# State-space output written by channel, in paired 64-column products, with other orders on all engines

## The chip, the cores and the metric

The kernel runs on the 8 cores of one Trainium2 chip. Each core works on one sequence of 512 tokens with 256 channels; all weights are on every core and nothing is exchanged. The metric is the device time of the slowest core in microseconds, the median of three runs. Every core has five engines with queues of their own, which work in the order they are given: TensorE (PE, with its weight loads as PEld), VectorE (DVE), ScalarE (ACT), GpSimd (POOL) and SyncE (SP), which here issues the loads and stores.

## The reference

Four layers follow each other, each ending in a layer norm without weights over the 256 channels (the residual sum is normalized). `P` below is 128.

```python
# 1 linear attention
kvt = cumsum(k * v, axis=tokens) * sqrt(256) / 512
x = norm(x + (q * kvt) @ Wo.T)
# 2 gated feed-forward, hidden 704, integer weights minus 128, scaled per output channel
x = norm(x + down(silu(gate(x)) * up(x)))
# 3 state space (8 heads of 64 channels, 64 states, 2 groups) beside an MLP of 1024
z, xb, B, C, dt = split(hs @ W_in)
state = state * exp(dt * A) + (dt * x) outer B     # token by token
y = C . state + D * x
yg = y * silu(z)
ssm = (yg * rsqrt(mean(yg * yg) + eps) * norm_w) @ W_out
mlp = gelu(hs @ fc1) @ fc2
x = norm(2 * hat + ssm + mlp)
# 4 gated feed-forward, hidden 704, ternary weights
x = norm(x + down(silu(gate(x)) * up(x)))
```

The recurrence is computed in four chunks of 128 tokens. Inside a chunk, the output of a head is a 128x128 matrix of C.B products, each multiplied by the decay between its two tokens, times `dt * x`. What comes from earlier chunks is C times the 64x64 state of the head, times the decay from the chunk's start to the token. The state itself moves once per chunk.

## The kernel before, in words

There is no scheduler. The table `STEPS` gives for each of four engines the order of its steps by hand, as pairs such as `("yi", 2)`; a function of each engine issues the instructions of a step, and semaphores carry what depends on what. The 8 banks of PSUM are handed out in turn, in the order in which TensorE's steps fill them: a step waits until the step eight banks earlier has been read. So the reader of a bank, often VectorE, also holds TensorE back.

A number that is not exact in 16 bits is carried as a high and a low half (`hi`, `lo`); `three` multiplies high by high, high by low and low by high. Weights of the two feed-forward layers are small integers, so their low halves come out as zeros: `restsum` sums their squares, VectorE turns that into a flag (`exact`), and `("branch", f)` loads the flag and jumps, on TensorE alone, to a copy of the steps up to `("join", f)` with or without the products with these low halves. The halves are made by ScalarE (`hi`) and VectorE (`lo`).

The steps of layer 3 that matter here, for a chunk c or a half h of 256 tokens:

- `small` (x, B, dt by token), `bc` (B and C by channel), `z` (gate), `decays` (sums of log decays), `spread` (log decays copied over 128 columns; VectorE's scan at L1087 turns them into the decay matrix `E`), `pairs` (C.B products, two products with 64 rows each, L596; VectorE multiplies them into `E`).
- `yi` (L605): per head `E` is the stationary side and 64 columns of `dt * x` move, which gives y by token. `yx` (L615): C stationary, state moving; VectorE scales it by the decay (L1129) and adds it (L1133). `dx`, on POOL, prepares D * x.
- `ds` (L623): the chunk's own addition to the state; `state` on VectorE.
- `gate` on POOL (L1295): y times silu(z). `turned` (L644): four transposes bring the gated y by channel, ScalarE copies them out (L890) and takes the sum of squares (L888). `wout` (L478) is the output product in 32 bits.

Layer 2 is `up0`, `down0` and layer 4 `up1`, `down1`; `tr`, `hs`, `tq` are transposes of a normalized half. `fc1` and `fc2` are the MLP and fill TensorE between steps of the state space. `k` (L749 on ScalarE), `v`, `q`, `out` are layer 1.

## Time and profile before

| | us |
|---|---|
| median of 3 runs | 144.02 |
| the three runs | 143.11, 144.02, 144.28 |
| span of the profiled execution, slowest core | 141.1 |
| spans of its 8 cores | 139.5 to 141.1 |
| PE busy (share of the span) | 120.2 (85%) |
| DVE busy | 100.9 (72%) |
| ACT busy | 92.6 (66%) |
| POOL busy | 57.5 (41%) |

The page gives the profiled execution by its span, from the first to the last instruction of its slowest core; no other time of that execution is listed, and the three runs are other executions. Its span lies 2.9 us under their median, and a difference in the span is read as a difference in the time.

### The profile page before, as it was taken

Reading aid. Unit: us, or ns where it says so; the run is one execution under the profiler, and the core shown is the slowest. Engines: PE = TensorE matmul, PEld = TensorE weight load, DVE = VectorE, ACT = ScalarE, POOL = GpSimd, SP = SyncE. Lnnn points to the kernel's source line nnn. Section 1 sums busy time; section 2 is a strip of 40 time slices with the busy share of each in tenths; the row PEclk is TensorE's granted clock in tenths of the full one; section 3 lists DMA queues with packets and bytes.
Section 4 is the critical chain, followed back from the end, with each engine's and each line's share of the span. In section 5 each row is a group of like instructions: output and inputs, shape, how many; then the busy total and the mean of one; then the engine's idle time right before and its main releaser. Section 6 shows DMA issues by size and latency. Waiting matters only on the chain.

```text
span 141.1 us, 2534 instructions; the slowest of 8 cores (139.5 to 141.1 us)
## 1 busy us (share of the span) xinstructions
PE 120.2 (85%) x876; PEld 93.3 (66%) x876; DVE 100.9 (72%) x217; ACT 92.6 (66%) x166; POOL 57.5 (41%) x108
## 2 busy tenths in 40 slices
PE   6595958987995599999999999999999999699610
PEld 4384836877784377847578545579899988588400
DVE  0359668939889665969969769799965037499960
ACT  3444687897769559956996989663915502967341
POOL 7200120077168338720299424100067603357681
PEclk9999996899999999999999999999999999999996
DMA  4999999991000000000297000000000000000022
GB/s 110 199 311 325 314 331 216 298 315 52 0 7 0 5 5 2 0 0 0 78 331 225 2 0 0 7 0 0 0 5 0 0 0 5 0 2 0 0 84 74
DMA packets 3983, 11.65 MB, mean 83 GB/s; under 512 B 512, under 2 KB 2048, under 8 KB 3584
## 3 DMA queue, kind: packets, MB, share of 16 engines
q1 hardware_dynamic: 3968, 11.44, 26.7%
q8 instruction: 10, 0.16, 0.4%
q14 instruction: 5, 0.04, 0.1%
HBM read 10.92 MB, written 0.52 MB: 81 GB/s over the span
## 4 chain that ended last, share of the span: by engine, by line
PE 62%; ACT 9%; DMA 7%; DVE 7%; POOL 4%; issue 4%; SPq 4%; POOLq 0%; DVEq 0%
PE bank L427 37%; DMA stage_a<-in_up0b 7%; PE bank L478 7%; PE bank L605 5%; PE bank L596 3%; PE bank L615 2%; PE bank L623 2%; PE bank L587 2%; DVE hsl L910 1%; ACT xn L793 1%; SPq L369 1%; ACT ffn_w L710 1%; PE bank L644 1%; POOL rs_ffn L1207 1%; ACT hat L799 1%
## 5 line engine op out<-in xcount | busy, mean ns | idle before, releaser
L1221 POOL TENSOR_TENSOR hl<-h,hh 128x256 f16<-128x256 f32 x20 | 16.3, 823 | 12.1 <-ACT hh L784 12.1
L768 ACT ACTIVATE sg<-bank,cols 128x256 f32<-128x256 f32 x20 | 9.3, 470 | 7.5 <-PE bank L427 7.4
L427 PE MATMUL bank<-th,ffn_w 128*128 128x256 f16 x60 | 12.3, 284 | 1.7 <-issue 1.3
L999 DVE SCALAR_TENSOR_TENSOR h<-bank,cols,sg 128x256 f32<-128x256 f32 (+1 forms) x24 | 11.1, 478 | 3.6 <-ACT sg L768 3.5
L1295 POOL TENSOR_TENSOR yy<-yy,zs 128x512 f32<-128x512 f32 x4 | 5.4, 1344 | 15.2 <-DVE yy L1133 15.2
L427 PE MATMUL bank<-tl,ffn_w 128*128 128x256 f16 x44 | 10.9, 279 | 0.0
L427 PE MATMUL bank<-fc_hi,ffn_w 128*128 128x256 f16 x64 | 10.8, 272 | 0.0
L427 PE MATMUL bank<-th,up_hi 128*128 128x256 f16 x44 | 9.9, 273 | 0.2 <-DVE tl L910 0.2
L427 PE MATMUL bank<-tl,up_hi 128*128 128x256 f16 x44 | 9.9, 273 | 0.0
L427 PE MATMUL bank<-early,attn_w 128*128 128x256 f16 x72 | 8.2, 273 | 1.7 <-DVE early L910 1.7
L1203 POOL TENSOR_SCALAR ve_attn<-mv_attn 128x2 f32<-128x2 f32 x2 | 0.5, 234 | 22.4 <-DVE mv_attn L958 22.4
L1087 DVE TENSOR_TENSOR_SCAN decay<-bank,entries 128x512 f32<-128x512 f32 x8 | 9.3, 1206 | 0.0
L784 ACT CAST hh<-h 128x256 f16<-128x256 f32 x20 | 7.7, 400 | 2.0 <-DVE h L999 1.9
L427 PEld LDWEIGHTS bank<-early,attn_w 128*128 128x128 f16 x72 | 7.0, 98 | 3.1 <-DVE early L910 2.2
L427 PE MATMUL bank<-fc_lo,ffn_w 128*128 128x256 f16 x32 | 8.7, 272 | 0.0
L605 PEld LDWEIGHTS bank<-early,decay 128*128 128x128 f32 x64 | 7.6, 192 | 1.0 <-issue 0.8
L427 PEld LDWEIGHTS bank<-th,ffn_w 128*128 128x128 f16 x60 | 6.1, 102 | 3.0 <-issue 2.0
L867 ACT ACTIVATE early<-bank,cols 128x512 f32<-128x512 f32 x8 | 5.5, 684 | 3.9 <-PE bank L427 2.6
L605 PE MATMUL bank<-early,decay 128*128 128x64 f32 x64 | 7.7, 273 | 0.0
L478 PE MATMUL bank<-wo,early 128*128 128x256 f32 x16 | 5.0, 463 | 3.1 <-DVE early L945 3.1
L478 PE MATMUL bank<-wout,attn_w 128*128 128x256 f32 x32 | 7.3, 381 | 0.0
L910 DVE TENSOR_TENSOR tl<-bank,th 128x512 f16<-128x512 f32 x4 | 2.8, 690 | 5.7 <-ACT th L754 5.7
(209 smaller groups left out, 372.1 us busy)
## 6 DMA issues: line engine op xcount, KB each, us to landing
stage_c<-in_dn SPq DMA_DIRECT2D x2, 768.0 KB, 10.9
stage_a<-in_up SPq DMA_DIRECT2D x1, 1408.0 KB, 7.7
stage_b<-in_fc SPq DMA_DIRECT2D x1, 1024.0 KB, 18.6
stage_a<-in_fc SPq DMA_DIRECT2D x1, 1024.0 KB, 7.7
stage_a<-in_up0b SPq DMA_DIRECT2D x1, 896.0 KB, 10.2
decay<-in_wssm SPq DMA_DIRECT2D x1, 776.0 KB, 14.1
early<-in_xt SPq DMA_DIRECT2D x2, 256.0 KB, 5.4
stage_a<-in_up0a SPq DMA_DIRECT2D x1, 512.0 KB, 7.0
```

The costliest lines, as they stand in the source:

```text
L427: op = mm(dst, left, right, start=first and n == 0, stop=last and n == len(pairs) - 1, skip_group_check=True)
L478: last = mm(dst[:, j * D:(j + 1) * D], act32[:, k, tile_tokens(i)], direct[w][:, k, :], start=k == 0 and j == 0, stop=k == nk - 1, skip_gr ...
L596: ready(mm(dst[:], bc32[part, 0, tile_tokens(c)], bc32[part, 1:, tile_tokens(c)], start=True, stop=True), name)
L605: last = mm(dst[:, h * HD:(h + 1) * HD], E[:, c, h, :], xdt[:, c % 2, h, :], start=True, stop=True)
L768: nc.scalar.activation(sg[:, q % 3, :], src[:, 0:HT], ACT.Silu, scale=scale[:, 2 * p:2 * p + 1]).then_inc(f["sg"], 1)
L784: nc.scalar.copy(hh[:, p, tokens(h)], h32[:, q % 3, :]).then_inc(f["hh"], 1)
L867: nc.scalar.activation(gl32[:, t % 2, :], src[:], ACT.Gelu_apprx_tanh, bias=col["fc1b"][:, t:t + 1], scale=1 / WS).then_inc(gl_done, 1)
L910: return v.tensor_tensor(out_, src, high, ALU.subtract)
L999: v.scalar_tensor_tensor(out=h32[p0:P, q % 3, :], in0=src[p0:P, c0:c0 + HT], scalar=scale[p0:P, t:t + 1], in1=sg[p0:P, q % 3, :], op0=ALU. ...
L1087: v.tensor_tensor_scan(E[:, c, g * GH:(g + 1) * GH, :].rearrange("p h t -> p (h t)"), src[:], entries[:], 0.0, ALU.mult, ALU.add).then_inc ...
L1221: g.tensor_tensor(hl[:, p, tokens(h)], h32[:, q % 3, :], hh[:, p, tokens(h)], ALU.subtract).then_inc(f["hl"], 1)
L1295: g.tensor_tensor(yy[:, c, :], yy[:, c, :], zs[:, c, :], ALU.mult).then_inc(yg_done, 1)
```

## The change

The output of the state space is now made by channel. For each head, `dt * x` (64 columns) is the stationary side and `E` (128 columns) moves, so the result has 64 partitions: even heads go to partitions 0 to 63 of a bank and odd heads to 64 to 127. The part from earlier chunks goes into the same bank: the state is stationary (128 rows by 64 columns) and moves `fromstart`, which is C already multiplied by the decay from the chunk's start. That decay comes from a second scan on VectorE over the same `spread` bank (64 partitions per group, two more scans per chunk from chunk 1 on) and one multiplication per chunk on POOL (`cf`). VectorE's scaling and second addition (L1129, L1133), `turned` and its copies are gone. `z` is made by channel too, `x` is transposed once per half (`xturn`, four transposes, one copy), and the sum of squares goes another way: ScalarE squares, POOL folds 512 to 128 columns in two additions (`fold`), and `squares` multiplies with a column of ones on TensorE. `ds` becomes two products of 64 columns. `small` has two copies on ScalarE where it had one.

All four orders are new. The first flag is now read in layer 3, after the steps whose products it would leave out, so these are all issued; the second is read after `("up1", 0, 1)`. Three steps `warm` are added: 9, 12 and 3 products with zeros or with the identity, whose results nobody reads, ahead of `k` 0, `tr` 0 and `up1` 0,4.

```diff
@@ STEPS, TensorE
-        ("k", 0), ("v", 0), ("q", 0), ("out", 0), ("k", 1), ("v", 1), ("q", 1), ("tr", 0), ("out", 1), ("up0", 0, 0),
-        ("up0", 0, 1), ("up0", 0, 2), ("up0", 0, 3), ("restsum", 0), ("branch", 0), ("up0", 0, 4), ("up0", 0, 5),
...
+        ("warm", "k0", 9), ("k", 0), ("v", 0), ("q", 0), ("out", 0), ("k", 1), ("v", 1), ("q", 1),
+        ("warm", "tr0", 12), ("tr", 0), ("out", 1), ("up0", 0, 0), ("up0", 0, 1), ("up0", 0, 2), ("up0", 0, 3),
...
@@ STEPS, ScalarE
-        ("rest", "up0a"), ("hi", "up0b"), ("k", 1), ("xa", 0), ("hi", "dn0"), ("tr", 0), ("hi", "wssm"), ("hi", "wz"),
...
+        ("rest", "up0a"), ("k", 1), ("hi", "up0b"), ("xa", 0), ("tr", 0), ("hi", "dn0"), ("up0", 0, 0),
...
@@ TensorE
-            def within(c):
...
-                for h in range(NH):
-                    last = mm(dst[:, h * HD:(h + 1) * HD], E[:, c, h, :], xdt[:, c % 2, h, :], start=True, stop=True)
...
-                for j in range(GH):
-                    last = mm(d4[:, :, j, :], bc32[:, 1 + j, tile_tokens(c)], st[:, (c - 1) % 2, :, j, :], start=j == 0,
-                              stop=j == GH - 1, skip_group_check=True)
...
+            def output(c):
+
+                dst = fill(f"y{c}")
+
+                def head(h):
+                    part = slice(h % 2 * HD, h % 2 * HD + HD)
+                    return dst[part, h // 2 * P:(h // 2 + 1) * P]
+
+                if c:
+                    pe.wait_ge(st_done, c)
+                    pe.wait_ge(cf_done, c)
+                    for h in range(NH):
+                        mm(head(h), st[:, (c - 1) % 2, h // GH, h % GH, :], fromstart[:, c - 1, h % GH, :], start=h < 2,
+                           stop=False, skip_group_check=True)
                 pe.wait_ge(xdt_done, c + 1)
                 pe.wait_ge(W_done, (c + 1) * NG)
                 for h in range(NH):
+                    last = mm(head(h), xdt[:, c % 2, h, :], E[:, c, h, :], start=not c and h < 2, stop=True,
+                              skip_group_check=True)
+                ready(last, f"y{c}")
...
-                ready(mm(dst[:], xbn[:, c, DXB:2 * DXB], xw.rearrange("p h d -> p (h d)"), start=True, stop=True),
-                      f"ds{c}")
+                for g in range(NG):
+                    part, heads = slice(g * HD, (g + 1) * HD), slice(g * GH * HD, (g + 1) * GH * HD)
+                    last = mm(dst[part, heads], bn[:, c, g * HD:(g + 1) * HD],
+                              xw.rearrange("p h d -> p (h d)")[:, heads], start=True, stop=True)
+                ready(last, f"ds{c}")
...
+            def square_sums(h):
+                dst = fill(f"squares{h}")
+                pe.wait_ge(sqs_done, TPH * (h + 1))
+                for j, i in enumerate(tiles(h)):
+                    last = mm(dst[:, j:j + 1], sqs[:, i, :], allone[:, 0:1], start=True, stop=True)
+                ready(last, f"squares{h}")
...
@@ VectorE
+                    if c:
+                        if g == 0:
+                            dve.wait_ge(firsts_done, NG * (c // TPH + 1))
+                        part = slice(g * HD, (g + 1) * HD)
+                        v.tensor_tensor_scan(fromstart[part, c - 1].rearrange("p j t -> p (j t)"), src[part, :],
+                                             firsts[part, c % 2].rearrange("p j t -> p (j t)"), 0.0, ALU.mult,
+                                             ALU.add).then_inc(F_done, 1)
...
-                    v.tensor_tensor(s3, s3, decs[:, hc, 0, cc, :].unsqueeze(2).to_broadcast([P, NH, HD]),
-                                    ALU.mult).then_inc(yb_done, 1)
...
+                v.tensor_tensor(y, src[:], y, ALU.add).then_inc(y_done, 1)
...
@@ GpSimd
+            def c_from_start(c):
+                pool.wait_ge(F_done, NG * c)
+                pool.wait_ge(bc_done, 3 * (c // TPH + 1))
+                f = fromstart[:, c - 1]
+                g.tensor_tensor(f, f, bc32[:, 1:, tile_tokens(c)], ALU.mult).then_inc(cf_done, 1)
...
+            def fold_squares(c):
+                pool.wait_ge(sq_done, c + 1)
+                of = sq[:, c % 2, :]
+                g.tensor_tensor(of[:, 0:2 * P], of[:, 0:2 * P], of[:, 2 * P:], ALU.add).then_inc(half_sum, 1)
+                pool.wait_ge(half_sum, c + 1)
+                g.tensor_tensor(sqs[:, c, :], of[:, 0:P], of[:, P:2 * P], ALU.add).then_inc(sqs_done, 1)
```

TensorE at the first flag, before: the flag's sum (three products with `rest`), the load of the flag and the jump stand inside layer 2. `th` and `tl` are the halves of the activation, `ffn0_w` the weights of layer 2 in both halves.

```order
L427 MATMUL bank4<-th,ffn0_w 128x256
L673 MATMUL bank5<-rest,allone 128x1 x3
L693 TENSOR_LOAD exact0
L693 ISA x2
L694 COMPARE_AND_BRANCH
L427 MATMUL bank6<-th,ffn0_w 128x256
```

And in the changed kernel, where they stand in layer 3, behind the products of `bc` 1,1 and ahead of the transposes `xturn` 1:

```order
L643 MATMUL bank6<-early,bn 64x256 x2
L439 MATMUL bank7<-hsh,wssm_hi 128x256
...
L439 MATMUL bank7<-hsh,wssm_lo 128x256
L724 TENSOR_LOAD exact0
L724 ISA x2
L725 COMPARE_AND_BRANCH
L653 MATMUL bank0<-ident,hat 128x128 x4
```

What moved: the steps from `up0` 0,4 to `down0` 1 have 100 products behind the jump where the flag holds, and 152 in the changed kernel.

TensorE at the end of layer 3, before: the last products of `fc2` 1, the transposes of chunk 3 (`yy`), those of the half 0 of layer 4 (`xa`), the second flag's sum, `wout` 1, the jump, layer 4.

```order
L427 MATMUL bank2<-fc2_hi,ffn0_w 128x256
L644 MATMUL bank3<-ident,yy 128x128 x4
L486 MATMUL bank4<-ident,xa 128x128 x4
L673 MATMUL bank5<-rest,allone 128x1 x2
L478 MATMUL bank6<-wout,attn_w 128x256 x8
L693 TENSOR_LOAD exact1
L693 ISA x2
L694 COMPARE_AND_BRANCH
L427 MATMUL bank7<-th,up1_hi 128x256
```

In the changed kernel:

```order
L439 MATMUL bank7<-fc2_hi,ffn0_w 128x256
L498 MATMUL bank0<-ident,xa 128x128 x4
L660 MATMUL bank1<-allone,hl 128x1 x2
L490 MATMUL bank2<-wout,attn_w 128x256 x8
L703 MATMUL bank3<-rest,allone 128x1 x2
L439 MATMUL bank4<-th,up1_hi 128x256
...
L439 MATMUL bank5<-th,up1_lo 128x256
L724 TENSOR_LOAD exact1
```

What moved: the transposes of chunk 3 are gone, `squares` 1 stands ahead of `wout` 1, and two steps of `up1` run with their low halves before the second flag is read.

VectorE around the chunks 1 and 2, before (`decay` is `E`, `ffn_w` the low half of the MLP's activation):

```order
L1087 SCALAR_TENSOR_TENSOR decay<-bank,entries 128x512 x2
L910 TENSOR_TENSOR ffn_w<-early,ffn_w 128x512
L1124 TENSOR_TENSOR yy<-bank,yy 128x512
L1129 TENSOR_TENSOR bank<-bank,decs 128x512
L1133 TENSOR_TENSOR yy<-bank,yy 128x512
```

In the changed kernel (`hh` holds `fromstart`; the scans print under the name of their form):

```order
L1138 SCALAR_TENSOR_TENSOR decay<-bank,entries 128x512
L1144 SCALAR_TENSOR_TENSOR hh<-bank,firsts 64x512
L1138 SCALAR_TENSOR_TENSOR decay<-bank,entries 128x512
L1144 SCALAR_TENSOR_TENSOR hh<-bank,firsts 64x512
L969 SCALAR_TENSOR_TENSOR dn_lo<-stage_c,dn_hi 128x512
L961 TENSOR_TENSOR ffn_w<-early,ffn_w 128x512
```

What moved: each chunk from 1 on has four scans where it had two, and one addition where it had a scaling and two additions.

## Rows read from the trace of the kernel before

**Rows 1.** The page: busy time of each engine, share of the span, instructions.

```profile
PE 120.2 (85%) x876; PEld 93.3 (66%) x876; DVE 100.9 (72%) x217; ACT 92.6 (66%) x166; POOL 57.5 (41%) x108
```

**Rows 2.** All cores: span, mean granted TensorE clock; the slowest and the quickest.

```profile
core 0: 141.1 us, clock 0.979
...
core 6: 139.5 us, clock 0.986
```

**Rows 3.** Windows, core 0: busy us and instructions of each engine, PE clock, DMA.

```profile
20.00:25.00 5.00, 3.59 (x15) 2.55 (x14) 4.39 (x8) 4.01 (x4) 0.00 (x0) 0.76 1.00 251
24.70:48.80 24.10, 19.09 (x163) 15.87 (x160) 19.12 (x42) 19.87 (x38) 12.01 (x18) 0.97 0.30 99
48.80:116.40 67.60, 67.54 (x468) 50.67 (x469) 50.74 (x100) 46.18 (x82) 27.52 (x41) 1.00 0.11 34
65.00:105.00 40.00, 40.00 (x267) 28.94 (x265) 34.46 (x55) 30.23 (x45) 14.67 (x15) 1.00 0.18 57
116.40:123.25 6.85, 5.45 (x48) 4.46 (x47) 3.98 (x12) 4.14 (x11) 2.46 (x6) 1.00 0.01 2
```

**Rows 4.** Chain that ended last: start us, us, what; xN counts its instructions.

```profile
21.77 2.98 PE bank L478 x8
24.75 5.90 PE bank L427 x48
...
31.41 1.15 issue
...
62.30 1.06 PE bank L596 x4
...
76.48 1.73 PE bank L605 x16
78.21 0.44 PE bank L644 x4
78.65 2.59 PE bank L427 x12
...
83.70 0.86 PE bank L623 x2
...
92.76 3.45 PE bank L478 x16
...
103.19 0.89 PE bank L615 x8
...
106.26 5.24 PE bank L427 x48
...
112.37 0.34 PE bank L673 x4
```

**Rows 5.** Timeline of TensorE before the first output projection ends.

```profile
14.80 4.09 PE L427 MATMUL bank<-early,attn_w 128*128 128x256 f16 x36
```

**Rows 6.** Timeline of ScalarE, the same stretch.

```profile
16.33 1.79 ACT L710 ACTIVATE ffn_w<-stage_a,zero_point 128x1792 f16<-128x1792 int32 x1 [1.09 <-DMA stage_a<-in_up0b]
18.03 0.58 ACT L749 ACTIVATE early<-bank 128x512 f32<-128x512 f32 x1
```

**Rows 7.** VectorE by line and shape, 48.8 to 116.4 us: busy, mean ns | idle before.

```profile
L1087 DVE TENSOR_TENSOR_SCAN decay<-bank,entries 128x512 f32<-128x512 f32 x8 | 9.3, 1206 | 0.0
L910 DVE TENSOR_TENSOR ffn_w<-early,ffn_w 128x512 f16<-128x512 f32 x8 | 5.4, 698 | 0.0
...
L1133 DVE TENSOR_TENSOR yy<-bank,yy 128x512 f32<-128x512 f32 x3 | 2.1, 692 | 0.1
L1129 DVE TENSOR_TENSOR bank<-bank,decs 128x512 f32<-128x512 f32 x3 | 2.1, 690 | 0.0
```

**Rows 8.** Timeline of VectorE: one operation, twice.

```profile
48.06 0.69 DVE L910 TENSOR_TENSOR hsl<-xn,hsh 128x512 f16<-128x512 f32 x1 [1.28 <-ACT xn L793]
...
56.76 1.36 DVE L910 TENSOR_TENSOR hsl<-xn,hsh 128x512 f16<-128x512 f32 x1 [1.45 <-ACT xn L793]
```

**Rows 9.** Timeline of POOL over the second of them.

```profile
56.52 2.49 POOL L1269 TENSOR_TENSOR early<-xbn,dt 128x512 f32<-128x512 f32 x2
```

More of the change, by code:

```diff
@@ L103 @@
     "pe": [
[9 rows of a table removed]
-        ("turned", 2), ("fc2", 1), ("turned", 3), ("tq", 0), ("restsum", 1), ("wout", 1), ("branch", 1),
[3 rows of a table removed]
[8 rows of a table added]
+        ("pairs", 2), ("spread", 3), ("pairs", 3), ("fc1", 5), ("wout", 0), ("fc1", 6), ("squares", 0), ("fc1", 7),
[4 rows of a table added]
     ],
@@ L119 @@
         ("hi", "wk"), ("split", 0), ("hi", "wv"), ("hi", "wq"), ("k", 0), ("hi", "up0a"), ("split", 1),
[10 rows of a table removed]
-        ("fc1", 7), ("rest", "up1"), ("rest", "dn1"), ("x2", 1), ("ynorm", 0), ("turned", 2), ("turned", 3),
[4 rows of a table removed]
-        ("last", 3),
[11 rows of a table added]
+        ("square", 2), ("rest", "up1"), ("square", 3), ("ynorm", 0), ("tq", 0), ("squares", 1), ("rest", "dn1"),
[3 rows of a table added]
+        ("uph1", 1, 4), ("uph1", 1, 5), ("up1", 1, 5), ("last", 0), ("last", 1), ("last", 2), ("last", 3),
     ],
@@ L678, in _ @@
                      "down0": down("0"), "hs": hs, "small": small, "bc": b_and_c, "decays": decays, "spread": spread,
-                     "pairs": pairs, "yi": within, "yx": across, "ds": state, "fc1": fc1, "z": gate, "turned": turned, "fc2": fc2, "wout": wout,
+                     "pairs": pairs, "y": output, "ds": state, "xturn": x_turn, "squares": square_sums,
+                     "fc1": fc1, "z": gate, "fc2": fc2, "wout": wout,
                      "tq": y_turn, "up1": up("1"), "down1": down("1")}
@@ L895, in _ @@
                     "hs": hs, "x2": x2_norm, "last": last_norm, "ynorm": y_norm, "hat": hat_norm, "xa": attn_norm,
-                    "small": small, "bc": b_and_c, "dte": step_sizes, "dt": step_logs, "decays": decays, "step": steps_out, "fc1": fc1, "z": gate, "silu": silu, "turned": turned, "tq": turn("tq", qh_done), "up1": up("1"),
+                    "small": small, "bc": b_and_c, "dte": step_sizes, "dt": step_logs, "decays": decays, "step": steps_out, "fc1": fc1, "z": gate, "silu": silu,
+                    "xturn": x_turned, "square": square, "squares": mean_squares, "tq": turn("tq", qh_done), "up1": up("1"),
                     "uph1": up_high("1")})
```

232 lines of the change are left out of this document (127 added, 105 removed), and 79 rows, old and new, of the table STEPS.

## The prediction

> **What bounds the kernel now.** I read the page first: TensorE is busy 85% of the span, VectorE 72%, ScalarE 66% [rows 1]. An average says little, so the windows by stage come next [rows 3]. From 48.8 to 116.4 us, the state space with its MLP, TensorE is busy 67.5 of 67.6 us, so there a product less is time less, as long as nobody else is late. In the middle of it, from 65 to 105, VectorE is busy 34.5 of 40 us: it is the engine that could be late. From 24.7 to 48.8, layer 2, no engine is full: TensorE 19.1, ScalarE 19.9 and VectorE 19.1 of 24.1 us. TensorE leaves 5.0 us there, a part of it at the flag (1.15 us of "issue" in the chain, [rows 4]). From 116.4 to 123.25, the last norm of layer 3, TensorE is busy 5.45 of 6.85 us.
>
> The cores tell one thing more [rows 2]: core 0 ended at 141.1 us with a mean clock of 0.979, core 6 at 139.5 with 0.986. In the window from 20 to 25 us core 0 has 0.76 [rows 3], that is, about half of it at 1.2 GHz instead of 2.4, after TensorE had waited. Four products of the output projection took 2.98 us there; eight took 3.45 us later, so four take 1.73 at the upper level [rows 4].
>
> The sum goes against the span of 141.1 us; the median of the runs, 144.02, stands 2.9 above it, and what changes the span is taken off the median.
>
> **Step 1, up to layer 2: 2.0 us less.** The copy of the second half's k stands at 18.03 because ScalarE first makes the high half of `up0b`, 1.79 us from 16.33 on [rows 6]. The change puts k ahead. What then holds v is its own product: the 36 products from 14.80 on take 4.09 us, so k is there at 16.2, v at 17.5 and q at 18.9 [rows 5]. Before, the output projection began at 21.77, 3.16 us after k's copy ended at 18.61; the same 3.1 us from 17.5 give 20.6. TensorE agrees: 18.9, then 12 products with zeros at 0.109 us (48 take 5.24, [rows 4]), 1.3 us, then four transposes at 0.44: 20.65. The zeros delay the transposes by half a microsecond, which lies under the wait for the projection; they are also what keeps the clock up here, so the projection takes 1.73. Layer 2 begins at 22.5 to 22.8 instead of 24.75. The nine products ahead of the first k lie in its wait for the loads and cost nothing; if that wait were gone they would cost 1.0 us.
>
> **Step 2, layer 2: 0.5 us of the 2.0 lost.** The late flag issues 52 products that were left out: 4+2+20+2 in `up0` and 12 for each half of `down0`. At 0.109 us they are 5.7 us. TensorE's work there becomes 19.1 + 5.7 - 0.7 for the slow clock (48 products took 5.90 us from 24.75 on and 5.24 later, [rows 4]) - 0.5 for the flag's sum = 23.6 us. The 5.0 us of idle time is the cover, and with it the 1.15 us at the flag that nothing replaces. ScalarE has its 19.9 us as before. From 22.7 on, 23.6 us of products end at 46.3; I add 1.0 us for waits that no order removes (the end of this layer goes TensorE, ScalarE, POOL, TensorE in turn), so layer 3 begins at 47.3 and not at 48.8. The step's own bounds are 0 and 5.0 us of wait.
>
> **Step 3, layer 3 on TensorE: 3.4 us less.** Taken away: four `yi` at 1.73 (the page's x16 are eight products of two passes each), three `yx` at 0.89, four `turned` at 0.44, three `ds` at 0.86 and the second flag's sum, 0.34, which moves behind `wout` 1: 14.3 us [rows 4].
>
> Added: the output by channel is 8 products for chunk 0 and 16 for each of the others, 56. One has 128 moving columns in 32 bits, as a product of `yx` has: 0.89/4 = 0.22 us. The trace has no two products side by side on different columns of the array. The nearest row is `pairs`, two products on different rows of it: L596 takes 1.06 us for both [rows 4], where one of 512 columns takes 0.86 (L623), so they run together and 0.2 us goes to the change of the array's form and back. One bound is 56 x 0.22 = 12.3 us, nothing together; the other 6.2 us. I take the second, since it is what the row with split products shows, and 0.2 us for each of four visits: 7.0 us. `ds` is two products of half the columns: 0.43 together and 0.2, three times, 1.9 us against 3 x (0.86 + 0.2) = 3.2. Two `xturn` are 0.9, two `squares` 0.34 each at most, 0.7, the first flag's sum half again the second's, 0.5: 11.0 us in all, so 3.3 to 3.4 us less. `z` by channel has twice the products at half the columns: 12 of 512 take 2.59 us and 24 of 256 take 2.62, nothing. Neither jump stalls: the products ahead of it are queued, as they were at the second flag, ahead of which TensorE has 0.06 idle us in 67.6 [rows 3].
>
> On column tiles the Trainium skill (TensorE: Matmul & The Clock Gate, "Why this matters for your kernels") gives 2.38 times for three of them, 0.79 of the ideal; by that, as an estimate, two give 1.59 times and the 12.3 us would become 7.7 instead of 6.2, 1.5 us more in the sum. The same skill (TensorEngine Tiling (Array Packing), "Key Properties") says that changing the tiling mode drains the engine; the trace agrees, with the 0.2 us at L596.
>
> **Step 4, the others in layer 3: 0.5 us lost.** VectorE gains six scans at 1.2 us, 7.2, and loses six operations at 0.69, 4.1 [rows 7]. The 64 partitions of a new scan don't shorten it, I take it, since its 512 columns are the same; a half as long would be the lower bound, 3.6. So 50.7 us of work become 53.8, in 64.2 us instead of 67.6. Between 65 and 105 it is closer: 34.5 + 3.1 us must fit into some 37 us, and they do only because about 3 us of weight halves (`lo` of `fc2` and of `fc1`) now come before the first scan. POOL gains three `cf` at 1.0 to 1.25 [rows 9] and four folds, each under 1.25 together, some 8 us on 27.5 of 67.6 [rows 3]. The 0.5 us is for banks that VectorE frees late; no row prices that, and its bounds are zero and the first rival below.
>
> **Step 5, the end: 0.2 us lost.** The eight products of `up1` with low halves and the flag's sum fall into TensorE's 1.4 idle us of the last window (0.9 + 0.34, [rows 3]); three products with the identity behind `tq` 1 cost 0.33 at most; one small operation of VectorE on the way to the norm 0.14. Some of it waits anyway. From there on the work is the same.
>
> Sum: -2.0 + 0.5 - 3.4 + 0.5 + 0.2 = **-4.2 us**, a span of 136.9 and a time of **139.8 us**.
>
> **The rivals.**
>
> *VectorE becomes the bound in layer 3* (18%). For: the tight sum of step 4, and that VectorE can be slowed by POOL. The same subtraction took 0.69 us at 48.06 and 1.36 at 56.76, where POOL worked from 56.52 to 59.01 [rows 8, 9]. POOL has 8 us more now, in the stretch with eight such subtractions of the MLP. Four of them so stretched cost 2.7 us: 142.5 us. Against: before, these eight took 0.70 in the mean [rows 7], with POOL busy 14.7 of 40 us [rows 3]. The skill (SBUF — State Buffer, "SBUF: two separate sides") calls this an exclusive lock, held for a whole instruction; the trace agrees in that the time doubles instead of growing a little.
>
> *Layer 2 does not hide the 52 products* (13%). TensorE waited 5.0 us there because its steps wait in order for ScalarE and POOL. If those waits stay, they come on top: 4.2 us more than in step 2, 144.0 us, no change. It decides if ScalarE, at 82% of that stage before, is what the products wait for, and not the other way round.
>
> *The paired products do not run together* (12%), the one that ends slower. Its place is the 56 products of `y` and the six of `ds`: 6.2 us more for the first and 1.3 for the second, 7.5 us. Against a gain of 4.2 that gives 147.3 us. The break-even is where 56 products take 10.4 us, 0.19 each. For: a pair on columns needs two sets of weights through the same rows, and no row shows that; L605 took 0.216 us for only 64 columns, so loading 128 by 128 weights in two passes was its limit, and half the weights loaded one after the other would be as slow. Against: `pairs`.
>
> The rest, 57%, is the forecast with its sizes: 138.0 to 141.4 us.
>
> **Numbers.** The range is 138.0 to 144.0: it leaves out the slow rival and a little on both sides. One per cent, what a measurement of this kernel can tell, is 1.4 us. Faster than 142.6: the forecast, half of the first rival and a third of the second, 0.70; within 1%: 0.18; slower than 145.5: 0.12.
>
> **What would show it.** Step 1: the first product with `ffn0_w` on TensorE near 22.7 us and no window at half clock before it. Step 2: the first product with `wssm` near 47.3, TensorE busy over 23 us between. Step 3: 16 products of `y` in about 1.9 us on the chain; 3.5 us would be the slow rival. Step 4: little idle time of TensorE between 65 and 105 that VectorE ended; the subtractions at L961 near 0.7 us in the mean. Step 5: 7 us from the end of `wout` 1 to the first product of the second half of layer 4. The forecast is wrong if any of these moves by over 1.5 us.

## The result and the profile after

The changed kernel was measured in two sets of runs. The first gave 137.40 and 137.76 us (137.6) beside 143.11 to 144.28 for the kernel before; the second gave 137.87, 138.03 and 138.07 beside 144.03 to 144.50, a ratio of 0.9567 (95% interval 0.9543 to 0.9591). The 138.0 us of the second set are what the experiments below are compared with, 6.0 us less than the 144.02 of the kernel before. The forecast was 139.8 us, with a range of 138.0 to 144.0; the first set lies 0.2 to 0.6 us under the range and the second at its lower end. In part of the runs of most kernels here two or more cores have a mean granted clock of 0.80 to 0.87; the times below are those of the other runs (where one time is given, there was one such run), and where such a run had to be used, only its undisturbed cores are read.

The page of the changed kernel (from the second set), and its slowest and quickest core:

```profile
PE 123.3 (91%) x1014; PEld 97.9 (72%) x1014; DVE 103.7 (76%) x218; ACT 92.7 (68%) x170; POOL 67.6 (50%) x114
```

```profile
core 5: 136.1 us, clock 0.992
...
core 7: 135.1 us, clock 0.996
```

TensorE has 3.1 us more work than before [rows 1] and ends 5 us sooner, at 91% busy instead of 85%. The cores lie 1.0 us apart; they were 1.6 apart [rows 2].

Windows of core 5 (columns as in [rows 3]), cut at the first product with `ffn0_w`, the first with `wssm`, the end of `wout` 1 and the first product of the second half of layer 4; in the middle the 65 to 105 us of [rows 3]:

```profile
22.96:48.17 25.21, 24.61 (x216) 20.79 (x214) 21.57 (x43) 22.56 (x41) 11.89 (x18) 1.00 0.37 109
48.17:111.48 63.31, 63.31 (x521) 47.71 (x520) 52.86 (x102) 45.38 (x86) 36.38 (x48) 1.00 0.12 36
65.00:105.00 40.00, 40.00 (x331) 27.79 (x329) 36.01 (x55) 28.27 (x43) 25.60 (x30) 1.00 0.01 1
111.48:118.50 7.02, 7.02 (x64) 6.04 (x65) 4.36 (x13) 4.31 (x11) 2.26 (x6) 1.00 0.01 2
```

Layer 2 lasts 25.2 us and layer 3 63.3, and in layer 3 TensorE has no idle time at all. Pieces of the chain that ended last on that core (start us, us, what):

```profile
19.37 1.31 PE bank L510 x12
...
21.16 1.98 PE bank L490 x8
...
47.55 0.76 PE bank L703 x6
...
63.92 0.58 PE bank L643 x4
...
68.90 1.02 PE bank L633 x16
...
75.13 1.02 PE bank L628 x16
76.16 0.88 PE bank L633 x16
...
107.92 3.58 PE bank L490 x16
```

From top to bottom: the 12 zeros; `out` 1, which now begins 0.6 us before its time in [rows 4]; the first flag's sum, still in layer 2; a `ds`; the 8 products of `y` 0 and the 8 and 8 of `y` 1, 1.02 and 1.90 us; `wout` 1. VectorE by line and shape (columns as in [rows 7]), 48.17 to 111.48 us:

```profile
L1138 DVE TENSOR_TENSOR_SCAN decay<-bank,entries 128x512 f32<-128x512 f32 x8 | 9.5, 1203 | 0.0
L1144 DVE TENSOR_TENSOR_SCAN hh<-bank,firsts 64x512 f32<-64x512 f32 x6 | 7.2, 1207 | 0.1
L961 DVE TENSOR_TENSOR ffn_w<-early,ffn_w 128x512 f16<-128x512 f32 x8 | 5.9, 756 | 0.0
```

The new scans (L1144) have 64 partitions and take what those with 128 take.

### The profile page after: what moved, and what is told of

Same layout as the page of the kernel before. It is cut to its first block, busy times and chain, and to the rows that moved or that the text cites. A ratio compares the mean times of both kernels' runs of the same rounds, so it can differ in the third digit from the quotient of the medians.

```text
span 155.9 us, 2819 instructions; the slowest of 8 cores (135.3 to 155.9 us)
## 1 busy us (share of the span) xinstructions
PE 145.5 (93%) x1014; PEld 110.5 (71%) x1014; DVE 105.5 (68%) x218; ACT 94.0 (60%) x170; POOL 66.4 (43%) x114
## 4 chain that ended last, share of the span: by engine, by line
PE 87%; DVE 3%; DMA 3%; POOL 2%; issue 1%; ACT 1%; SPq 0%; POOLq 0%; DVEq 0%
PE bank L439 59%; PE bank L490 8%; PE bank L613 3%; DMA early<-in_xt 3%; PE bank L604 3%; PE bank L633 3%; PE bank L628 2%; PE bank L498 2%; PE bank L510 1%; PE bank L643 1%; PE bank L593 1%; POOL rs_ffn L1261 1%; PE bank L703 1%; DVE early L990 1%; PE bank L653 1%
## 5 line engine op out<-in xcount | busy, mean ns | idle before, releaser
L439 PE MATMUL bank<-th,ffn_w 128*128 128x256 f16 x88 | 17.9, 305 | 0.0
L439 PE MATMUL bank<-tl,ffn_w 128*128 128x256 f16 x44 | 13.4, 305 | 0.0
L439 PE MATMUL bank<-fc_hi,ffn_w 128*128 128x256 f16 x64 | 12.9, 305 | 0.0
L439 PE MATMUL bank<-tl,up_hi 128*128 128x256 f16 x44 | 12.1, 305 | 0.0
L439 PE MATMUL bank<-th,up_hi 128*128 128x256 f16 x44 | 12.1, 305 | 0.0
L439 PEld LDWEIGHTS bank<-th,ffn_w 128*128 128x128 f16 x88 | 9.6, 109 | 2.1
L1353 POOL TENSOR_TENSOR attn_w<-yy,zs 128x512 f32<-128x512 f32 x4 | 5.6, 1388 | 7.2 <-DVE yy L1188 7.2
L439 PEld LDWEIGHTS bank<-fc_hi,ffn_w 128*128 128x128 f16 x64 | 6.9, 108 | 1.8 <-issue 0.4
L490 PEld LDWEIGHTS bank<-wout,attn_w 128*128 128x128 f32 x32 | 7.0, 223 | 1.3 <-issue 0.2
L439 PE MATMUL bank<-ffn_w,hh 128*128 128x256 f16 x40 | 8.0, 305 | 0.0
```

Of the source, the lines that this page charges most:

```text
L439: op = mm(dst, left, right, start=first and n == 0, stop=last and n == len(pairs) - 1, skip_group_check=True)
L490: last = mm(dst[:, j * D:(j + 1) * D], act32[:, k, tile_tokens(i)], direct[w][:, k, :], start=k == 0 and j == 0, stop=k == nk - 1, skip_gr ...
L1353: g.tensor_tensor(ygt[:, :, tile_tokens(c)], yy[:, c], zs[:, :, tile_tokens(c)], ALU.mult).then_inc(yg_done, 1)
```

## The experiments

My theory after the result: TensorE's work in its order sets the time of layer 3, the paired products do run together, and in layers 1 and 2 the gain comes from full clock and from a flag that nobody waits for. Its rivals: VectorE is the bound; the pairing is not what shortens `y`; the zeros make the early gain; the 52 products of layer 2 are paid in full.

**Once more, unchanged (a0_again).** 

> The changed kernel itself, as the reference of this call. Expected: 137.6 us, 6 us under the kernel before; spans of undisturbed cores 135 to 136.5 us. If the kernel before has spans of about 142 here at 144 us, then the profiled execution of before (141.1) was a quick one, and 1 us of the missed 2 us is in the base and not in a step.

Measured: 137.87 to 138.07, as above. The kernel before took 144.03 to 144.50 us in this set, and the slowest cores of those runs had spans of 142.3 to 142.8. The profiled execution, with 141.1, was a quick one.

**Even heads first (e1_halves).**

```diff
-                for h in range(NH):
+                for h in (*range(0, NH, 2), *range(1, NH, 2)):
```

> The output products of a chunk are issued for heads 0, 2, 4, 6 and then 1, 3, 5, 7, in place of 0 to 7: same products, but neighbours in the queue use the same 64 columns of the array. Theory (neighbours on different columns run together, and TensorE sets the time in layer 3): each of the 7 groups of eight goes from 0.87 to about 1.75 us less one overlap at the middle, 56 products at 0.2 instead of 0.11 us, so +4.5 to +6 us on the changed kernel's 137.6. Rival 1 (they never run together or the loads limit them): no change, and a group of 16 takes 1.9 us as before. Rival 2 (TensorE has slack in layer 3): the groups get longer but the time moves by under 2 us.

Measured: 140.34 us, 2.3 more than the changed kernel; between the theory (4.5 to 6) and the first rival (nothing). Its chain, core 0:

```profile
75.16 1.18 PE bank L628 x13
76.35 0.06 PE bank L633
76.40 0.05 PE bank L628
...
76.67 0.99 PE bank L633 x13
```

The 16 products from 75.16 to 77.66 take 2.50 us in place of 1.90. In the middle, where the last odd heads of L628 meet the first even ones of L633, the records alternate at 0.05 and 0.06 us: pairs also form between two groups. So the run shows that the order matters, but not what the pairing is worth in full.

**All heads on one side (e5_one_side).**

```diff
-                    part = slice(h % 2 * HD, h % 2 * HD + HD)
+                    part = slice(0, HD)
```

The output of the odd heads now lands where that of the even heads belongs. Number, size and order of the instructions are the same.

> The changed kernel with every head's output product on columns 0 to 63 of the array, none on 64 to 127 (the output of odd heads lands where that of even heads belongs; number, size and order of instructions are as in the changed kernel). Theory A, pairs of column halves run at once and TensorE sets the time: the 56 products of y go one after the other at 0.22 us, a group of 8 takes 1.7 instead of 1.02 and one of 16 some 3.5 instead of 1.9, so the kernel is 5.5 to 6.5 us slower: 143.5 to 144.5 us. It is then as slow as the kernel before, so that the pairing is worth more than the whole gain. Rival B, the products run one after the other in the changed kernel too and the small times of the rows come from 64 columns of weights loading faster: the same time as the changed kernel, 138.0. With even heads first (e1_halves, 2.4 us slower) about half of the pairing was still there, and this run should be clearly slower than that.

Measured: 144.27 us, 6.2 more; the chain of a core at full clock:

```profile
75.94 1.89 PE bank L628 x16
77.83 1.75 PE bank L633 x16
```

3.64 us for what took 1.90, and layer 3 lasts 69.4 us (48.11 to 117.50) instead of 63.3, with TensorE still busy all of it. The same 56 products with nothing beside them cost more than the kernel's whole gain: theory A. The prediction's slow rival had priced `y` at 6.2 us too, and 1.3 for `ds`, which stayed paired here.

**The new scans twice (e4_scan_twice).**

```diff
+                        for done in (zp_done, F_done):
                             v.tensor_tensor_scan(...).then_inc(done, 1)
```

VectorE also waits for the first of the two before it starts the second.

> Each of the six new scans on VectorE is done twice, 7.3 us more work for VectorE in layer 3, nothing else. Theory (VectorE, 52.7 of 63.2 us busy and 36.1 of 40 in the middle, has little slack): the slack of the middle, 3.9 us, takes a part and +2 to +4 us come out. Rival (VectorE is far from the path, the orders give it room): under +1 us.

Measured: 145.17, 145.46 and 146.03 us, 7.4 more for 7.3 us of VectorE's work; beyond the theory's 2 to 4. Not all of that is the wait for VectorE. Cores at full clock end at 140.9 to 142.2 us, 6.1 later in the mean than those of the changed kernel. The slowest ones, which end at 142.9 to 144.2, have a mean clock of 0.966 to 0.981 (one of them, core 5, had 0.92 between 60 and 105 us, where TensorE now waits). Core 4, at full clock, layer 3, its middle, and TensorE's groups with their idle time and what ended it:

```profile
47.60:117.00 69.40, 64.34 (x519) 47.56 (x519) 60.54 (x108) 45.34 (x86) 36.02 (x48) 1.00 0.12 33
60.00:105.00 45.00, 39.94 (x306) 26.76 (x304) 43.50 (x64) 27.76 (x45) 23.43 (x29) 1.00 0.02 6
```

```profile
L604 PE MATMUL bank<-ident,step 128*128 128x128 f32 x24 | 3.4, 279 | 1.4 <-DVE yy L1191 1.4
...
L628 PE MATMUL bank<-hh,st 128*64 128x128 f32 x32 | 2.2, 279 | 1.8 <-DVE hh L1145 1.8
...
L643 PE MATMUL bank<-early,bn 128*64 128x256 f32 x12 | 2.0, 404 | 1.7 <-DVE hh L1145 1.7
```

VectorE is busy 43.5 of 45 us, TensorE idles 5.1 us, nearly all of it ahead of `y`, `ds` and `spread`, and layer 3 lasts 69.4 us instead of 63.3.

**The new scans a quarter as wide (e8_half_scans).**

```diff
-                        v.tensor_tensor_scan(fromstart[part, c - 1].rearrange(...), src[part, :], ...
+                        v.tensor_tensor_scan(fromstart[part, c - 1, 0], src[part, 0:P], ...
```

> The changed kernel with each of the six new scans over the first head of its group only, 128 of 512 columns (the decays from the start of a chunk are left out for the other heads): VectorE does some 5 us less in layer 3, TensorE the same. Theory A, TensorE's 63.3 us of work in 63.3 set layer 3: 137.7 to 138.1 us, nothing gained. Rival B, VectorE ends the waits there as well, and e4_scan_twice, where 7.3 us more of it came out whole, shows the same slope below: 134 to 136 us.

Measured on undisturbed cores: spans of 135.2 to 136.4 us, 135.9 in the mean; those of the changed kernel have 134.8 to 136.5, 135.6 in the mean. Core 4, layer 3, and the scans:

```profile
47.88:111.41 63.53, 63.52 (x520) 47.48 (x519) 50.15 (x102) 45.49 (x86) 36.09 (x48) 1.00 0.11 36
```

```profile
L1144 DVE TENSOR_TENSOR_SCAN hh<-bank,firsts 64x128 f32<-64x128 f32 x6 | 2.4, 408 | 0.1
```

The scans take 4.8 us less and VectorE 2.7 (some of its other operations grew longer, such as four that make weight halves, from 686 to 966 ns), and layer 3 lasts 63.5 us, as before the edit: theory A. With the run before it: TensorE sets layer 3 of the changed kernel, and VectorE is so close behind that of 7.3 us of work added to it at this place 6.1 come out in layer 3.

**Layer 2 without the 52 products, no flag asked (e2_lean).** The steps of layer 2 from `up0` 0,4 on are issued as behind a jump.

```diff
+                    if len(arg) == 1 or arg >= (0, 4):
+                        skipped.update(EXACT[0])
+                    step(*arg)
+                    skipped.clear()
```

> The 52 products with the zero low halves in layer 2 (from up0 0,4 to down0 1) are left out without asking any flag; the result is the same for these weights. Theory (with the late flag TensorE is full in layer 2, 24.6 of 25.2 us, but ScalarE with 22.6 of 25.2 is right behind): 5.7 us of products go, the stage shortens by 1 to 2.5 us, 135 to 136.5 us. Rival 1 (TensorE alone sets this stage): -5.5 us, 132. Rival 2 (the products were hidden, as the prediction had it): under 0.6 us.

Measured: 138.28 us, no gain. Core 0:

```profile
22.90:47.10 24.20, 19.29 (x163) 15.35 (x161) 21.14 (x42) 22.11 (x41) 11.86 (x18) 1.00 0.33 108
40.00:45.00 5.00, 2.58 (x20) 1.87 (x20) 4.15 (x8) 4.95 (x11) 4.33 (x6) 1.00 0.00 2
45.00:50.00 5.00, 4.43 (x27) 3.27 (x28) 4.27 (x12) 3.93 (x8) 0.19 (x1) 0.75 0.00 0
```

TensorE works 19.3 us instead of 24.6, but layer 2 lasts 24.2 instead of 25.2: ScalarE's 22.1 us are the next bound, so the 52 products (5.7 us) cost 1.0. And that 1.0 us does not reach the end: the clock is lowered from 45 to 50 us (0.75), behind a window in which TensorE was busy 2.6 of 5.

**The same with 12 products ahead of `hs` 0 (e9_lean_zeros).**

```diff
-        ("hs", 0), ("down0", 1)
+        ("warm", "hs0", 12), ("hs", 0), ("down0", 1)
```

> The changed kernel with the 52 products of layer 2 left out without a flag, as in e2_lean (138.3 us; first wssm at 47.1 us, but half clock from 47.5 to 51 us), and 12 products with zeros put ahead of hs 0, where TensorE idles 2.4 us in e2_lean. Theory A, e2_lean lost to the clock what it gained in layer 2: with the zeros no window after 45 us is at half clock and the 1.0 us stays gained: 137.0 to 137.4 us. Rival B, the 52 products are hidden altogether and the early start of layer 3 is given back by VectorE, which has some 1.5 us to spare there: 138.0 to 138.4 us at full clock.

Measured: 137.94 to 138.50 us. The windows from 45 to 50 us of core 0 and of core 6:

```profile
45.00:50.00 5.00, 4.68 (x42) 3.94 (x41) 4.28 (x14) 3.82 (x8) 0.19 (x1) 1.00 0.01 3
```

```profile
45.00:50.00 5.00, 4.68 (x27) 3.38 (x28) 4.14 (x12) 3.69 (x8) 0.10 (x1) 0.70 0.01 3
```

Same work, same 4.68 us busy; one core keeps its clock and one loses it. Cores that keep it end at 134.4 to 135.4 us, 0.7 earlier than in the changed kernel, those that lose it at 136.1 to 136.7, and the slowest counts. So the 12 products kept the clock on some cores only, and what picks them no record shows. Theory A held in part, and for the cores at full clock alone: in the mean layer 3 begins 1.0 us earlier on them than on the cores of the changed kernel, and they end 0.7 earlier. The time itself lies near the 138.0 to 138.4 us of rival B.

**Without the 24 zeros (e3_no_zeros).**

```diff
-        ("warm", "k0", 9), ("k", 0), ("v", 0), ("q", 0), ("out", 0), ("k", 1), ("v", 1), ("q", 1),
-        ("warm", "tr0", 12), ("tr", 0), ...
+        ("k", 0), ("v", 0), ("q", 0), ("out", 0), ("k", 1), ("v", 1), ("q", 1),
+        ("tr", 0), ...
```

> The changed kernel without its 24 products with zeros (9 ahead of k 0, 12 ahead of tr 0, 3 ahead of up1 0 4). Theory A, zeros hold the clock: without the 12 the idle stretch ahead of the transposes opens again (before: 1.1 us busy of 2.5 between 20.0 and 22.5), TensorE falls to half clock behind it on some or all cores, as on core 0 of before (0.51 in 22.5 to 25), and the first product with ffn0_w comes at 23.9 to 24.5 instead of 22.9: 139.0 to 139.8 us. Rival B, the zeros only fill idle time and the new order of the vector engines' work alone brought layer 2 forward: the transposes may even begin up to 0.5 us earlier, 137.5 to 138.2 us, and no core shows half clock between 20 and 25 us.

Measured: 138.12 to 139.93, median 139.0; 1.0 us more. The place was wrong, though: no core lost time or clock between the transposes and layer 2 (granted clock 1.00 from 15 to 35 us on all eight). From the first product with `wo` to the first with `ffn0_w` it takes 9.5 us on all eight cores, as with the zeros. What varies is when `wo` begins: 12.4 to 15.8 us, and with zeros 12.7 to 13.5. TensorE's timeline on core 3, first without the zeros and then with them, and a window of core 6 without:

```profile
7.49 6.94 PE L439 MATMUL bank<-early,attn_w 128*128 128x256 f16 x36 [1.93 <-DVE early L961]
```

```profile
5.35 1.19 PE L510 MATMUL bank<-hh 128*128 128x256 f16 x9
6.37 1.47 PE L439 MATMUL bank<-early,attn_w 128*128 128x256 f16 x12
8.65 2.88 PE L439 MATMUL bank<-early,attn_w 128*128 128x256 f16 x24 [0.80 <-DVE attn_w L969]
```

```profile
10.00:12.50 2.50, 2.50 (x14) 1.80 (x13) 0.58 (x1) 1.57 (x2) 0.00 (x0) 0.51 0.95 289
```

Without the zeros core 3 has 1.93 idle us and then needs 6.94 us for the 36 products of k, v and q; with 9 zeros (1.19 us) ahead of them they take 1.47 + 2.88. On cores 2, 6 and 7 they take 5.39, 5.77 and 5.77 us without the zeros. With them every core needs 4.1 to 4.35, also one whose k begins as late as 7.70 us. Cores 6 and 7 show the clock for such a stretch, 0.51 and 0.50. Cores 2 and 3 show 1.00 in the same windows, so on these two half clock is read from the length of the products alone. Theory A, at another place than I had put it.

**The first 9 zeros alone (e11_only_first_zeros).** The 12 and the 3 are taken out.

> The changed kernel with the 9 products with zeros ahead of k 0 alone; the 12 ahead of tr 0 and the 3 ahead of up1 0 4 are gone. In the traces the stretch from the first product with wo to the first with ffn0_w takes 9.5 us on every core with the zeros and without them (before: 9.5 to 11.7), while the first product with wo comes between 12.7 and 13.5 us with the zeros and between 12.4 and 15.8 without. Theory A, only the 9 matter: first ffn0_w product at 22.2 to 23.0 us on all cores, 137.7 to 138.3 us, as the changed kernel. Theory B, the 12 matter too: 138.5 to 139.3 us, with cores over 23.5.

Measured: 137.78 and 138.18 us, first `ffn0_w` products from 22.3 to 23.3: theory A. In the changed kernel the 12 and the 3 do nothing that the time shows, and the clock from 15 to 35 us is 1.00 on every core without them.

**The zeros in the kernel before; the first 9 in it (e7_before_zeros, e13_before_first_zeros).** Two runs, `("warm", "k0", 9)` and in the first also `("warm", "tr0", 12)` put into its table.

> The kernel before with the zeros alone: 9 products ahead of k 0 and 12 ahead of tr 0, nothing reordered. Theory A, the first step of the change was won by order and zeros each for a part: the 9 take away the late start of some cores (first wo product at 13.5 at the latest instead of 14.8), the stretch from there to the first ffn0_w product stays at 9.5 to 11.5 us since the orders of the vector engines stay: 143.3 to 144.2 us, at most 0.7 less than before. Theory B, the zeros are the whole of it: the first ffn0_w product at 23 us on all cores and 142.3 to 142.8 us.

> The kernel before with 9 products with zeros ahead of k 0 and nothing else. In e7_before_zeros, with 12 more ahead of tr 0, the time was 147.4 to 149.2 us, and TensorE went to half clock behind the flag's read. Theory A, the earlier start of layer 2 does it, since the flag's sum is ready no sooner and TensorE waits longer for it: the 9 alone do the same, 146.5 to 149 us. Theory B, the 12 do it (the work at tr 0 changes what the clock does later): 143.3 to 144.3 us, as expected of zeros that only take away late starts.

Measured: with both 147.39 to 149.18 us, 3.6 more than before (ratio 1.0251, 1.0189 to 1.0313); with the 9 alone 143.78 and 144.28, as before. Neither theory of the first run foresaw a loss. TensorE in it, core 0, at the flag, and a window:

```profile
29.44 0.80 PE L673 MATMUL bank<-rest,allone 128*128 128x1 f32 x6 [0.55 <-ACT decay L740]
31.58 0.27 PE L427 MATMUL bank<-th,ffn_w 128*128 128x256 f16 x1 [1.34 <-issue]
```

```profile
30.00:35.00 5.00, 3.66 (x24) 3.04 (x24) 4.15 (x8) 4.18 (x11) 3.69 (x5) 0.75 0.47 166
```

It waits for the flag's sum and for its read, and is at half clock for part of 30 to 40 us. The kernel before waits as long for the read (1.34 us on core 0) and keeps full clock there on seven of its eight cores. Its core 1 does not:

```profile
30.00:35.00 5.00, 3.66 (x20) 2.92 (x20) 3.66 (x7) 3.58 (x10) 3.09 (x5) 0.68 0.43 167
```

The clocks of all cores show what moved. From 20 to 25 us two cores of the kernel before are lowered (0.74 and 0.76) and five of the run with the 9 alone (0.66 to 0.80). All seven have full clock behind the flag. With the 12 no core is lowered from 20 to 25, and all eight are from 30 to 35 (0.61 to 0.83); their layer 2 lasts 26.4 to 28.9 us instead of 23.6 to 25.6. So the 12 do hold the clock where the prediction put them, in the order of before, and every core then loses it at the flag, at a higher price. Why there is open. In the changed kernel, which reads no flag in layer 2, they do neither.

**The kernel before with its flag read late (e6_before_late_flag).**

```diff
-        ("up0", 0, 3), ("restsum", 0), ("branch", 0), ("up0", 0, 4)
+        ("up0", 0, 3), ("up0", 0, 4)
...
-        ("down0", 1), ("join", 0), ("small", 0)
+        ("down0", 1), ("restsum", 0), ("branch", 0), ("join", 0), ("small", 0)
```

On VectorE the test of the flag moves too, behind the statistics of layer 2.

> The kernel before with only its first flag moved: the sum, the copy for the flag and the branch stand behind down0 1 instead of behind up0 0 3, so the 52 products of layer 2 that it left out are issued. Theory A, idle time of TensorE in layer 2 hides most of them: 5.0 us idle of 24.1 there, 0.3 to 1.5 us slower, 144.3 to 145.5 us, with the first wssm product at 49 to 50 us on core 0. Rival B, the waits stay and the products come on top of them: 5.7 less 1.0 us for the flag's sum and its wait, 4 to 4.7 us slower, 148 to 148.8 us. If the clock matters more than the products (half clock on core 0 from 22.5 to 25), part of it may come back: below 144.3 us would say so.

Measured: 150.67 and 150.90 us, 6.7 more; beyond both theories. Core 0, layer 2, and the product behind the read:

```profile
24.07:54.12 30.05, 24.91 (x215) 20.74 (x215) 22.16 (x49) 20.61 (x39) 11.88 (x21) 0.96 0.25 80
50.00:55.00 5.00, 1.95 (x13) 1.45 (x13) 2.83 (x9) 0.00 (x0) 1.64 (x6) 0.69 0.00 2
```

```profile
54.12 0.38 PE L427 MATMUL bank<-wssm_hi,hsh 128*128 128x264 f16 x1 [3.05 <-issue]
```

TensorE has 5.8 us more work in layer 2, and the layer lasts 5.8 us longer, with 5.1 us of idle time as before. These are not the same waits, though, so rival B is right in part only. Before, 1.34 us of 5.0 were the flag's read and 3.7 the other waits; now the read takes 3.05 and the others 2.1. So 1.6 us of the products filled old waits and 4.2 came on top. Less the 1.3 that the old read cost, that is 2.8 us for the layer without the new read, between the two theories. Behind the read the clock is lowered and layer 3 lasts 2.0 us longer (69.6).

**The changed kernel with its flag read at once (e14_flag_at_once).**

```diff
-        ("down0", 1), ("restsum", 0), ("small", 0)
+        ("down0", 1), ("restsum", 0), ("branch", 0), ("join", 0), ("small", 0)
@@ VectorE
-        ("small", 0), ("exact", 0)
+        ("exact", 0), ("small", 0)
```

> The changed kernel with its first flag read right behind its sum at the end of layer 2, ahead of small 0, and not 40 steps later; it jumps over nothing in both. Theory A, the read stalls TensorE for the sum's way through VectorE and the load, 3.05 us in e6_before_late_flag, and the clock falls behind it as it did there: 141.5 to 144 us. Theory B, layer 3 has waits for hs and its halves at this place that hide the read: 138.0 to 139.0 us.

Measured: 144.35 us, 6.3 more, for a jump over nothing. Core 0, the flag's sum and the product behind the read on TensorE, the test on VectorE, and a window:

```profile
46.54 0.83 PE L703 MATMUL bank<-rest,allone 128*128 128x1 f32 x6
51.14 0.38 PE L439 MATMUL bank<-wssm_hi,hsh 128*128 128x264 f16 x1 [3.77 <-issue]
```

```profile
49.77 0.11 DVE L1212 TENSOR_SCALAR exact<-bank 1x1 int32<-1x1 f32 x1
```

```profile
50.00:55.00 5.00, 3.86 (x18) 2.64 (x19) 0.51 (x4) 1.20 (x5) 1.23 (x4) 0.50 0.00 0
```

3.77 us idle, and then 0.50 of the clock. Theory A, and 0.35 us above its range. The idle time has two parts: 2.4 us in which the test stands behind other work of VectorE's order, and 1.3 from the end of the test to the next product. In the kernel before the test runs at once, behind a sum that ends at 31.23, and the product comes 1.15 us after it:

```profile
31.25 0.16 DVE exact L1157
31.41 1.15 issue
```

So most of the price of a read right behind its sum is the place of the test in VectorE's order; no run put the test first there.

**The flag where it still saves products (e10_flag_mid).** Sum behind `up0` 1,0, read behind `down0` 0, 12 products ahead of `hs` 0; the 12 ahead of `tr` 0 are gone.

> The changed kernel with its first flag summed behind up0 1 0 and read behind down0 0, so that the low products of up0 1,1 to 1,5 are left out by the jump again, and 12 products (of the identity with itself) ahead of hs 0 where TensorE then idles; the 12 ahead of tr 0 are gone. Theory A, layer 2 ends a little earlier because TensorE is no longer full and ScalarE sets its end: layer 3 from 47.3 instead of 48.1 us, 137.3 to 137.8 us. Theory B, the read of the flag stands in TensorE's queue and waits for VectorE, as in e6_before_late_flag, where it cost over 2 us: 138.5 to 140 us. Theory C, half clock from 45 us on on some cores takes the gain back: 138.0 to 138.4.

Measured: 145.09 and 145.84 us. Core 0, the sum:

```profile
36.81 1.41 PE L703 MATMUL bank<-rest,allone 128*128 128x1 f32 x6 [4.21 <-ACT decay L771]
```

I had put the sum ahead of its input: ScalarE's square of `dn0` came 4.21 us later, and the granted clock was 0.62 from 35 to 40 us and 0.70 in the five behind. Layer 3 begins at 55.45 us instead of 48.1. Slower than theory B, and by another wait than the one it names.

**No first flag (e12_no_first_flag).** Its squares on ScalarE, its sum, test and jump are gone, as are the 12 zeros; the result is the same.

```diff
-EXACT = (("up0a", "up0b", "dn0"), ("up1", "dn1"))
+EXACT = ((), ("up1", "dn1"))
```

> The changed kernel without the first flag: its three sums of squares on ScalarE, its sum on TensorE, its test on VectorE and its jump are gone, and so are the 12 products ahead of tr 0. Nothing that is computed changes, since all products with low halves of layer 2 are issued in the changed kernel too. Theory A, TensorE is full in layer 2 (24.6 of 25.2 us) and ScalarE's 2 to 3 us there are not what it waits for: TensorE has 0.5 us less, 137.3 to 137.8 us. Theory B, ScalarE's sums hold up its evictions, which hold up TensorE: 136.5 to 137.3 us. Theory C, nothing comes of it: 137.8 to 138.2 us.

Measured: 137.45 to 137.82 us in five runs, median 137.75, ratio to before 0.9565 (0.9524 to 0.9605), next to 0.9567 for the changed kernel. Core 0, layer 2:

```profile
22.30:47.20 24.90, 23.99 (x210) 20.09 (x208) 21.15 (x42) 19.68 (x37) 11.88 (x18) 1.00 0.41 118
```

TensorE has 0.6 us less and layer 2 is 0.3 shorter. The time is in the range of theory A, but the 0.3 us in the medians are less than the intervals, so theory C is not excluded; the simpler kernel is at least no slower.

## Why the prediction was right and wrong

*The base, the step that failed.* Of the span the prediction says that "what changes the span is taken off the median". That took 4.2 us from 144.02, and carried along the 2.9 us between that median and the span of 141.1. Nothing showed that a span of 141.1 goes with a time of 144.0, and it does not. In 25 runs of the kernel before, the time lies 1.67 to 1.77 us over the span of that run's slowest core; the slowest core of a run is 142.4 us in the mean, and the profiled execution was a quick one. So 1.2 us of the 2.9 were not a fixed distance but a slow core that the profile did not have. About 0.6 us of this is a gain that the sum had no term for: the slowest core lay 1.2 us over the mean of the eight in those 25 runs, and lies 0.3 to 0.6 over it in the changed kernel. Without the zeros (e3_no_zeros) it lies 0.7 to 1.7 over it. In the kernel before, the 9 alone bring it to 0.6 and 0.9, but the time stays. With 1.7 in place of 2.9 the same sum gives 138.6, inside the range and 0.6 from the 138.0 measured.

*Step 1: -2.0 forecast, -1.6 measured* (here and below core 0 of the kernel before against core 5 of the changed one). Layer 2 begins at 22.96 us for 22.7 forecast; before, its first product is at 24.54 (the 24.75 of the prediction is where the chain has it). The reason was half wrong. The 9 zeros, which were to cost and bring nothing, keep the clock up under k, v and q. The 12, which were to hold the clock behind them, do nothing in the changed order, where it holds without them. The 9.5 us from `wo` to layer 2 on every core, before up to 11.7, come from the orders: e3_no_zeros has them without any zeros, and the run of the kernel before with the 9 has 9.8 to 12.5.

*Step 2: +0.5 forecast, +0.9 measured.* The idle time does cover most of the 52 products: 5.7 us of them cost 1.0 in this stage (e2_lean). TensorE's work was 24.6 us for 23.6 forecast, its waits 0.6 for 1.0. Of the 1.0 us of work, 0.7 is the first flag's sum: the prediction took it out of this stage and priced it, at 0.5, in step 3, but it stands ahead of the first product with `wssm`. With the sum counted where it stands, the forecast for step 2 was +1.0, which is what came. The price also hangs on the orders. In that of before 4.2 us of the same products came on top (e6_before_late_flag), so the rival that layer 2 does not hide them (13%), wrong here, was near the truth there; and the flag is free only where other work lies between its sum and its read.

*Step 3: -3.4 forecast, and step 4: +0.5; -4.3 measured for both, -2.9 forecast* (-3.4 with the flag's sum left in step 2). Pairing was the right call. 8 products take 1.02 us with the change of form and 0.88 without, 0.11 each; four visits sum to 6.7 for 7.0 forecast. The change of form costs 0.15 for 0.2 forecast. `ds` takes 0.43 to 0.58 for 0.63. By the estimate from the Trainium skill (TensorE: Matmul & The Clock Gate, "Why this matters for your kernels"), 1.59 times for two column tiles, 56 products would take 7.7 us. Here they take 6.7 with their changes of form, and 16 of them 1.90 us against 3.64 in the one-sided run, 1.92 times; the measurement decides. What was removed comes to 14.8 us of the chain (forecast 14.3). What was added comes to 9.9: `y` 6.7, `ds` 1.6, `xturn` 0.9, `squares` 0.7; forecast 11.0, or 10.5 without the flag's sum. The 0.6 us between this difference and the 4.3 measured the prediction had left out: work behind divided products is slower at its start. The 48 products of `fc2` behind `y` take 5.35 us beside 5.24 [rows 4], and `spread` behind `pairs` 1.02 beside 0.87. That neither jump stalls came true, but not for the reason given, the products queued ahead of it: they are there in e14_flag_at_once too. VectorE's test of the first flag ends at 51.2 us, and TensorE comes to its read at 65.9.

*Step 4, the term of the sum that was missed.* The 0.5 us for banks freed late, which no row priced, did not come: TensorE is busy 63.31 of 63.31 us. The scans take 1.21 us with half the partitions, as forecast, and VectorE is at 52.9 us, 0.9 under the forecast. The subtractions at L961 went from 698 to 756 ns in the mean [rows 7], not to double. So the rival of VectorE as the bound (18%) was wrong for this kernel and near: in e4_scan_twice, with 7.3 us more for VectorE, it comes true. POOL slowing VectorE, which the rival counted on, shows in those 58 ns at most.

*Step 5: +0.2 forecast, -0.1 measured.* From the end of `wout` 1 to the second half of layer 4 it takes 7.0 us, as the prediction said, with TensorE busy throughout; the way from there to the end is 0.3 us shorter, and why is not shown.

*The rival that pairs do not run together* (12%) is refuted by the 0.88 us of L633 and by e5_one_side.

In all: -4.2 us forecast and -5.0 measured from core to core, and a base 1.2 us too high; 139.8 less 0.8 and 1.2 is 137.8, beside 138.0. Of the errors in the steps, 0.9 us is a gain of steps 3 and 4 that was forecast too small, 0.4 a gain of step 1 forecast too large, and 0.3 lies in step 5; the place of the flag's sum moves 0.5 between steps 2 and 3 and changes nothing in the total.

## What to carry to other kernels

A difference read from one profiled execution should not be taken off a time of other executions before it is known how the slowest core of that profile stands to theirs; here this was 1.2 us, the largest single error. A flag that an engine reads for itself costs nothing that the trace shows if other work lies between its sum and its read. Right behind its sum it costs 1.3 us of idle time where the other engine tests it at once, and 3.1 and 3.8 us with a lowered clock behind where the test has to wait its turn. Where nothing depends on the flag any more, take it out. Outputs of 64 columns should be issued in turn for the left and the right half of the array, not half after half.

## What I had not expected of the hardware

Two 32-bit products of 64 columns side by side run at full overlap: 16 in 1.90 us against 3.64 on one side. Products whose halves are not neighbours in the queue still overlap where two groups meet.

Idle time of TensorE is paid behind it: after 1.9 idle us at 5.5 to 7.5 the 36 products of k, v and q took 6.94 us instead of some 4.2, and the 3.77 idle us of e14_flag_at_once left a clock of 0.50 over the next 5 us. Two cores with the same work and the same 4.68 us busy were granted 1.00 and 0.70. And holding the clock at one place can cost it at the next: 12 products ahead of `tr` 0 in the kernel before took the two lowered cores away there and lowered all eight at the flag.
